# Graph attention layer on eight cores: the first token tile turned into two PSUM banks, its columns shared by VectorE and ScalarE

## The chip, the cores and the metric

One Trainium2 chip, one program on its 8 cores, each core with an eighth of the graphs. The metric is the device time of the slowest core in microseconds; lower is better. Before the change it is 294.2 us, the median of 3 runs (294.14 to 294.78).

## What is computed

128 graphs of 64 nodes with 512 features go through one transformer layer whose attention is masked by the graph's adjacency:

```
nx = layernorm(x) * ln1_g + ln1_b
q, k, v = nx @ Wq + bq, nx @ Wk + bk, nx @ Wv + bv        # 8 heads of 64
out = softmax(where(adj, q k^T / 8, -1e9)) v @ Wo + bo
x = x + out
nx = layernorm(x) * ln2_g + ln2_b
x + gelu(nx @ W1 + b1) @ W2 + b2                          # 512 -> 2048 -> 512
```

Everything is float32 to the outside.

## The kernel before, in words

A core holds 16 graphs, that is 1024 rows (tokens) of 512 features, handled as 8 sub-tiles m of 128 rows and as 2 tiles of 512 rows. A product of two float32 matrices is made of three float32r products of 512 columns: every operand is split into `hi` (rounded to float32r) and `lo` (the float32 value minus `hi`), and hi x hi, lo x hi and hi x lo are summed in PSUM.

Each engine runs its own list of operations, written out by hand, in order, and waits on semaphores. The change touches only the start, where the first four sub-tiles are normalised, turned and multiplied with Wv:

- **SyncE** loads x sub-tiles 0 and 1, the four chunks of Wv, x sub-tiles 2 and 3, then Wq, Wk and the rest, with nothing waited for in this part.
- **VectorE** takes the statistics of each row (`row_stats`, L885, `mean_and_variance`, L890 and L892), **GpSimd** makes 1/sqrt(var + eps) of them (`norm_power`, L465), and VectorE normalises (`normalise`, L899). The result is `z`, and z_ready counts it.
- **TensorE** turns z in four 128x128 pieces (`turn(m)`, L1241), into the bank `ps_zT` for even m and `ps_pT` for odd m.
- The turned rows are scaled by ln1_g and shifted by ln1_b while they are copied out of PSUM, piece by piece: `zT_full`. Sub-tile 0 is copied by VectorE (`full_zT0`, L908), the others by ScalarE (`full_zT`, L609). ScalarE then makes `zT_hi` from `zT_full` (`hi_zT`, L618) and VectorE makes `zT_lo` from both (`lo_zT`, L914).
- A weight chunk is split by ScalarE (`cut_hi`, L596) and by GpSimd (`cut_lo`, L471); the last chunk of Wv and two of Wq get their lo part from VectorE (L919).
- TensorE computes the four V units of tile 0 in `first_v(t)` (L1228): 12 products of 512 columns each, with `turn(t + 1)` between two of them. After them come the Q units (`unit`, L1169 to L1171), the K units, and then the rest of the layer.
- `warm_up(n)` (L1406) is a run of n dummy products on TensorE. There are 6 before the turning of the ln1 rows, 3 after it, and 9 after `turn(0)`.

In `first_v(0)` the products come in three passes of four chunks: z hi with weight hi, z lo with weight hi, z hi with weight lo. After that, in the list of VectorE, `lo_zT(0)` stands ahead of `row_stats(2)`:

```
row_stats(0); mean_and_variance(0); row_stats(1); normalise(0)
mean_and_variance(1); full_zT0(); normalise(1); lo_zT(0)
row_stats(2); mean_and_variance(2); cut_lo(V_CHUNK + KC - 1); normalise(2)
row_stats(3); mean_and_variance(3); lo_zT(1); normalise(3); lo_zT(2)
```

Of the kernel before, what the change touches and what calls it, by code (L numbers as in the profile page):

```python
# [21 lines left out]
ALU = mybir.AluOpType  # L22
# [11 lines left out]
SL = 4  # L34
# [10 lines left out]
WARM_UP = (9, 9)  # L45
# [31 lines left out]
def build_program():  # L77
# [27 lines left out]
    with ctx:  # L105
# [3 lines left out]
        def sem(name):  # L109
            return ctx.enter_context(nc.semaphore(name))  # L110
# [159 lines left out]
        zT_full_first = sem("zT_full_first")  # L270
# [55 lines left out]
        def normed(m):  # L326

            return z_next[:, m - SL, :] if SL <= m < SUBS else z[:, m % 2, :]

        def turned(m):  # L330

            return ps_zT[:, :, :] if m % 2 == 0 or m >= SUBS else ps_pT[:, :, :]

# [257 lines left out]
        def _(act):  # L591
# [19 lines left out]

            def hi_zT(m):
                hi, _, full = transposed_rows(m)
                if m == 0:
                    act.wait_ge(zT_full_first, KC)
                else:
                    act.wait_ge(zT_full_ready, KC * m)
                act.activation(hi, full, ACT.Copy).then_inc(zT_hi_ready, 1)  # L618
# [259 lines left out]
        def _(dve):  # L878
# [23 lines left out]
            def full_zT0():  # L902
                _, _, full = transposed_rows(0)
                g_col, beta_col = ln_cols(0)
                dve.wait_ge(zT_done, 1)
                dve.wait_ge(ln1_ready, 1)
                for c in range(KC):
                    dve.tensor_scalar(full[:, c, :], turned(0)[:, c, :], g_col[:, c:c + 1], beta_col[:, c:c + 1],  # L908
                                      ALU.mult, ALU.add).then_inc(zT_full_first, 1)

            def lo_zT(m):
                hi, lo, full = transposed_rows(m)
                dve.wait_ge(zT_hi_ready, m + 1)
                dve.tensor_tensor(lo, full, hi.bitcast(FP32), ALU.subtract).then_inc(zT_ready, 1)  # L914
# [128 lines left out]
            dve.wait_ge(cols_loaded, 16)  # L1043
# [122 lines left out]
        def _(pe):  # L1166
# [43 lines left out]
            def first_v(t, turn_at=None):  # L1210


                await_bank(("unit", t))
                own = slice(t * P, (t + 1) * P)
                passes = ((0, 0), (1, 0), (0, 1)) if t == 0 else ((0, 0), (0, 1), (1, 0))
                products = [(lhs, rhs, c) for lhs, rhs in passes for c in range(KC)]
                for k, (lhs, rhs, c) in enumerate(products):
                    if k == turn_at:
                        turn(t + 1)
                    if k == 0:  # L1220
                        pe.wait_ge(zT_hi_ready, t + 1)
                    if c == 0 and lhs == 1:
                        pe.wait_ge(zT_ready, t + 1)
                    if t == 0 and lhs == rhs:
                        pe.wait_ge(w_hi_ready, V_CHUNK + c + 1)
                    elif t == 0 and rhs == 1:
                        await_weight(pe, V_CHUNK + c)
                    ins = pe.matmul(ps_unit[t % 2][:, :], (zT_hi, zT_lo)[lhs][0][:, c, own], wv[rhs][:, c, :],  # L1228
                                    start=k == 0, stop=k == len(products) - 1)
                ins.then_inc(unit_done, 1)  # L1230

            def turn(m):

                pe.wait_ge(z_ready, m + 1)
                if m == 2:
                    pe.wait_ge(zT_full_first, KC)
                elif m > 2:
                    full = m - 1 if m < SUBS else m
                    pe.wait_ge(zT_full_ready, KC * (full - 1))
                for c in range(KC):  # L1240
                    ins = pe.transpose(turned(m)[:, c, :], normed(m)[:, c * P:(c + 1) * P], ident[:, :])  # L1241
                ins.then_inc(zT_done, 1)
# [62 lines left out]
            def first_hidden_pair():  # L1305

                for q, passes in ((0, ((0, 0), (1, 0))), (1, ((0, 0), (1, 0))), (0, ((0, 1),)), (1, ((0, 1),))):
                    for lhs, rhs in passes:
                        if lhs == 0 and rhs == 0:
                            await_bank(("hidden", q))  # L1310
                        if q == 0 and lhs == 0:
                            pe.wait_ge((zT_hi_ready, zT_ready)[rhs], SUBS + SL)
# [103 lines left out]
            first_v(0, 1)  # L1416
# [109 lines left out]
```

## Time and profile before

| what | value |
|---|---|
| median of 3 runs | 294.2 us |
| the profiled execution | 294.26 us |
| its longest core span, first to last instruction | 292.7 us (cores: 291.4 to 292.7) |
| what lies around the span | 294.26 - 292.7 = 1.56 us |
| TensorE busy | 284.5 us, 97% |
| VectorE, ScalarE, GpSimd busy | 166.2, 147.3, 156.7 us |
| mean granted TensorE clock | 0.999 to 1.000 on every core |

Times in a timeline count from the first instruction of the core that it is of. Where nothing else is said the core is core 7, one of the two slowest. PE is TensorE's matmul, DVE is VectorE, ACT is ScalarE, POOL is GpSimd. Matmuls overlap: of two rows of PE that follow each other, the starts tell how long one group holds the engine.

### The profile page before, as it was taken

To read this page: it belongs to the slowest core of one execution; us is meant where nothing else is said; L and a number is where in the kernel's file an instruction comes from. 1 tells how busy PE (TensorE), PEld (TensorE's weight loads), DVE (VectorE), ACT (ScalarE), POOL (GpSimd) and SP (SyncE) were. 2 spreads that over 40 slices of the span, in tenths; PEclk is the share of its full clock that TensorE was granted. 3 is DMA by queue.
4 is the path that set the end of the run, shared out by engine and by line. 5 is a ranking of instruction groups with operands and counts; after the bars stand their busy time and mean duration, and the time that the engine had idled before them with its cause. 6 is when DMAs were issued, how large, how long until landed. Compare 5 with 4: busy or idle time off the path is not lost.

```text
span 292.7 us, 5354 instructions; the slowest of 8 cores (291.4 to 292.7 us)
## 1 busy us (share of the span) xinstructions
PE 284.5 (97%) x1749; PEld 230.7 (79%) x1749; DVE 166.2 (57%) x264; ACT 147.3 (50%) x281; POOL 156.7 (54%) x128
## 2 busy tenths in 40 slices
PE   6899999999999999999999999999999999999995
PEld 5677888777877877778777888888888888888884
DVE  2647622576584647876689746574855644323233
ACT  2676369431476457658878527415235443333230
POOL 1634953992035005977750795998989995000000
PEclk9999999999999999999999999999999999999999
DMA  5999400004004000070497004050845300000003
GB/s 147 290 297 178 153 0 3 0 2 146 0 3 144 2 2 0 5 231 20 108 253 216 0 0 105 7 144 0 125 165 143 146 0 0 2 0 1 0 0 146
DMA packets 16299, 23.31 MB, mean 80 GB/s; under 512 B 1416, under 2 KB 8720, under 8 KB 16272
## 3 DMA queue, kind: packets, MB, share of 16 engines
q1 hardware_dynamic: 16256, 22.96, 28.1%
q8 instruction: 15, 0.25, 0.3%
q14 instruction: 12, 0.10, 0.1%
q10 hardware_dynamic: 16, 0.00, 0.0%
HBM read 20.86 MB, written 2.10 MB: 78 GB/s over the span
## 4 chain that ended last, share of the span: by engine, by line
PE 92%; ACT 2%; DMA 1%; issue 1%; DVE 1%; POOL 1%; DVEq 0%; ACTq 0%; POOLq 0%
PE ps_unit L1169 15%; PE ps_unit L1171 14%; PE ps_unit L1170 14%; PE ps_o L1170 5%; PE ps_o L1169 5%; PE ps_o L1171 5%; PE ps_pair L1169 5%; PE ps_pair L1170 4%; PE ps_pair L1171 4%; PE ps_pT L1170 2%; PE ps_pT L1169 2%; PE ps_pT L1171 2%; PE ps_zT L1241 2%; PE ps_o L1281 2%; PE ps_pair L1256 2%; PE ps_unit L1228 2%
## 5 line engine op out<-in xcount | busy, mean ns | idle before, releaser
L471 POOL TENSOR_TENSOR w_lo<-w_raw,w_hi 128x512 fp32r<-128x512 f32 x24 | 33.2, 1405 | 16.9 <-ACT w_hi L596 16.9
L490 POOL TENSOR_TENSOR left_raw<-left_raw,left_raw 128x512 f32<-128x512 f32 x24 | 34.7, 1452 | 13.2 <-DVE T_lo L994 9.6
L973 DVE TENSOR_TENSOR h_lo<-h,h_hi 128x512 fp32r<-128x512 f32 x24 | 23.7, 989 | 22.0 <-ACT h_hi L688 21.7
L513 POOL TENSOR_TENSOR left_part<-left_raw,left_part 128x512 fp32r<-128x512 f32 x20 | 27.3, 1389 | 7.9 <-ACT left_part L699 7.9
L688 ACT ACTIVATE h_hi<-h 128x512 fp32r<-128x512 f32 x23 | 14.6, 634 | 29.3 <-PE ps_o L1171 28.4
L465 POOL TENSOR_TENSOR rstd<-var_eps,neg_half 128x1 f32<-128x1 f32 x16 | 10.1, 631 | 34.0 <-DVE var_eps L892 34.0
L1171 PE MATMUL ps_o<-w_hi,h_lo 128*128 128x512 f32 x64 | 24.9, 389 | 0.0
L1169 PE MATMUL ps_o<-w_lo,h_hi 128*128 128x512 f32 x64 | 24.9, 389 | 0.0
L1170 PE MATMUL ps_o<-w_hi,h_hi 128*128 128x512 f32 x64 | 24.9, 389 | 0.0
L676 ACT ACTIVATE h<-h,cols_sb 128x512 f32<-128x512 f32 x16 | 11.5, 717 | 23.8 <-DVE h L1009 23.8
L699 ACT ACTIVATE left_part<-left_raw 128x512 fp32r<-128x512 f32 x20 | 11.6, 622 | 15.8 <-POOL left_raw L490 15.8
L973 DVE TENSOR_TENSOR h_lo<-snap,h_hi 128x512 fp32r<-128x512 f32 x8 | 5.9, 741 | 17.2 <-ACT h_hi L688 17.2
L885 DVE BATCH_NORM_STATS2 stats<-rows 128x6 f32<-128x512 f32 x16 | 11.0, 690 | 5.9 <-DMA rows<-x 5.1
L1171 PEld LDWEIGHTS ps_o<-w_hi,h_lo 128*128 128x128 f32 x64 | 12.0, 188 | 2.5
L1169 PEld LDWEIGHTS ps_o<-w_lo,h_hi 128*128 128x128 f32 x64 | 12.0, 188 | 2.5
L1170 PEld LDWEIGHTS ps_o<-w_hi,h_hi 128*128 128x128 f32 x64 | 12.0, 188 | 2.5
L596 ACT ACTIVATE w_hi<-w_raw 128x512 fp32r<-128x512 f32 x24 | 13.8, 625 | 0.0
L914 DVE TENSOR_TENSOR zT_lo<-zT_full,zT_hi 128x512 fp32r<-128x512 f32 x8 | 5.5, 692 | 14.3 <-ACT zT_hi L618 14.3
L609 ACT ACTIVATE yT_full<-ps_zT,cols_sb 128x128 f32<-128x128 f32 x32 | 12.1, 464 | 2.5 <-PE ps_zT L1241 2.4
L1169 PE MATMUL ps_unit<-zT_lo,wk_hi 128*128 128x512 f32 x32 | 13.1, 409 | 0.0
L1169 PE MATMUL ps_pair<-w_lo,h_hi 128*128 128x512 f32 x32 | 12.8, 399 | 0.3 <-DVE h_lo L973 0.2
L1169 PE MATMUL ps_unit<-zT_lo,wq_hi 128*128 128x512 f32 x32 | 12.8, 400 | 0.0
(186 smaller groups left out, 815.8 us busy)
## 6 DMA issues: line engine op xcount, KB each, us to landing
left_raw<-W SPq DMA_DIRECT2D x28, 256.0 KB, 4.6
w_raw<-W SPq DMA_DIRECT2D x16, 256.0 KB, 7.6
rows<-x SPq DMA_DIRECT2D x8, 256.0 KB, 8.5
w_raw<-W SPq DMA_DIRECT2D x2, 1024.0 KB, 5.7
out<-rows SPq DMA_DIRECT2D x8, 256.0 KB, 2.2
wv_raw<-Wv SPq DMA_DIRECT2D x4, 256.0 KB, 6.4
wq_raw<-Wq SPq DMA_DIRECT2D x4, 256.0 KB, 8.5
wk_raw<-Wk SPq DMA_DIRECT2D x4, 256.0 KB, 8.8
```

The source lines that it names most:

```text
L471: pool.tensor_tensor(lo, raw, hi.bitcast(FP32), ALU.subtract).then_inc(w_ready_pool, 1)
L490: pool.tensor_tensor(out[:, :, :], a[:, :, :], b[:, :, :], sign).then_inc(left_sums, 1)
L513: pool.tensor_tensor(lo[:, :, :], raw[:, :, :], hi[:, :, :].bitcast(FP32), ALU.subtract)\
L596: act.activation(hi, raw, ACT.Copy).then_inc(w_hi_ready, 1)
L609: act.activation(full[:, c, :], turned(m)[:, c, :], ACT.Identity, bias=beta_col[:, c:c + 1], scale=g_col[:, c:c + 1]).then_inc(zT_full_rea ...
L676: ins = act.activation(h_rows(r), h_rows(r), ACT.Gelu, bias=b1_col[:, c:c + 1])
L688: act.activation(h_hi[:, r % 2, :], h_rows(r), ACT.Copy).then_inc(late_h_hi_ready, 1)
L699: act.activation(hi[:, :, :], raw[:, :, :], ACT.Copy).then_inc(left_hi_ready, 1)
L973: dve.tensor_tensor(h_lo[:, q % 2, :], h_rows(q), h_hi[:, q % 2, :].bitcast(FP32), ALU.subtract)\
L1169: pe.matmul(ps, lhs_hi, rhs_lo, start=start, stop=False, skip_group_check=adds_on)
L1170: pe.matmul(ps, lhs_hi, rhs_hi, start=False, stop=False, skip_group_check=adds_on)
L1171: return pe.matmul(ps, lhs_lo, rhs_hi, start=False, stop=stop, skip_group_check=adds_on)
```

## The change

Sub-tiles 0, 2 and 3 are turned into two banks: pieces 0 and 1 as before, pieces 2 and 3 into a half of `ps_pair`. VectorE copies out pieces 0 and 1, ScalarE pieces 2 and 3. For sub-tile 0 both engines write `zT_hi` straight from PSUM in a first pass and `zT_full` in a second one, so that the copy that made `zT_hi` from `zT_full` is gone. VectorE may begin when half of the turning is done (`first_half_turned`). The 9 dummy products after `turn(0)` become 5. `first_v(0)` takes its products in another order, and `turn(1)` stands after two of them instead of one. In VectorE's list `lo_zT(0)` moves behind the statistics of sub-tile 2, and `lo_zT(1)` ahead of those of sub-tile 3.

```diff
-WARM_UP = (9, 9)
+WARM_UP = (9, 5)
...
+        def shared_turned(m, c):
+            if c < KC // 2:
+                return turned(m)[:, c, :]
+            return ps_pair[:, 1 - m % 2, (c - KC // 2) * P:(c - KC // 2 + 1) * P]
...
# ScalarE
                 act.wait_ge(zT_done, m + 1)
-                if m == 1:
-                    act.wait_ge(ln1_ready, 1)
+                if m in (2, 3):
+                    for c in range(KC // 2, KC):
+                        act.activation(full[:, c, :], shared_turned(m, c), ACT.Identity, bias=beta_col[:, c:c + 1],
+                                       scale=g_col[:, c:c + 1]).then_inc(zT_full_ready, KC // 2)
+                    return
...
+            def first_columns(out, done):
+                for c in range(KC // 2, KC):
+                    act.activation(out[:, c, :], shared_turned(0, c), ACT.Identity, bias=ln1_cols[:, KC + c:KC + c + 1],
+                                   scale=ln1_cols[:, c:c + 1]).then_inc(done, 1)
...
             cut_hi(V_CHUNK)
-            hi_zT(0)
+            act.wait_ge(ln1_ready, 1)
+            act.wait_ge(zT_done, 1)
+            first_columns(transposed_rows(0)[0], first_hi_act)
             for c in range(1, KC):
                 cut_hi(V_CHUNK + c)
+            first_columns(transposed_rows(0)[2], first_full_act)
             full_zT(1)
             hi_zT(1)
             out_unit(0, 0)
...
# VectorE
+            def first_columns(out, done):
+                for c in range(KC // 2):
+                    dve.tensor_scalar(out[:, c, :], shared_turned(0, c), ln1_cols[:, c:c + 1],
+                                      ln1_cols[:, KC + c:KC + c + 1], ALU.mult, ALU.add).then_inc(done, 1)
+            def shared_columns(m):
+                _, _, full = transposed_rows(m)
+                dve.wait_ge(zT_done, m + 1)
+                for c in range(KC // 2):
+                    dve.tensor_scalar(full[:, c, :], shared_turned(m, c), ln1_cols[:, c:c + 1],
+                                      ln1_cols[:, KC + c:KC + c + 1], ALU.mult, ALU.add).then_inc(shared_full_dve, 1)
...
             mean_and_variance(1)
-            full_zT0()
+            dve.wait_ge(ln1_ready, 1)
+            dve.wait_ge(first_half_turned, 1)
+            first_columns(transposed_rows(0)[0], first_hi_dve)
             normalise(1)
-            lo_zT(0)
+            first_columns(transposed_rows(0)[2], first_full_dve)
             row_stats(2)
             mean_and_variance(2)
+            lo_zT(0)
             cut_lo(V_CHUNK + KC - 1)
             normalise(2)
+            lo_zT(1)
             row_stats(3)
             mean_and_variance(3)
-            lo_zT(1)
+            shared_columns(2)
             normalise(3)
             lo_zT(2)
+            shared_columns(3)
...
# TensorE
-                passes = ((0, 0), (1, 0), (0, 1)) if t == 0 else ((0, 0), (0, 1), (1, 0))
-                products = [(lhs, rhs, c) for lhs, rhs in passes for c in range(KC)]
+                if t == 0:
+                    products = [(0, 0, c) for c in range(KC)] + [(0, 1, c) for c in range(KC - 1)]
+                    products += [(1, 0, c) for c in range(KC)] + [(0, 1, KC - 1)]
+                else:
+                    products = [(lhs, rhs, c) for lhs, rhs in ((0, 0), (0, 1), (1, 0)) for c in range(KC)]
...
                     if t == 0 and lhs == rhs:
                         pe.wait_ge(w_hi_ready, V_CHUNK + c + 1)
+                        if c < KC // 2:
+                            pe.wait_ge(first_hi_dve, c + 1)
+                        else:
+                            pe.wait_ge(first_hi_act, c - KC // 2 + 1)
...
-            first_v(0, 1)
+            first_v(0, 2)
```

The first number of a product says which part of z it takes, the second which part of the weight (0 hi, 1 lo), the third the chunk.

## Rows read from the trace of the kernel before

**Rows 1.** What TensorE waited for in the whole span: engine, tile, line, releaser.
```profile
PE ps_unit L1228 <- ACT zT_hi L618: 0.9, 3, 0.5
...
PE ps_pair L1169 <- DVE h_lo L973: 0.2, 1, 0.2
```

**Rows 2.** TensorE's timeline up to the first Q unit.
```profile
1.94 2.90 PE L1406 MATMUL ps_unit<-ident 128*128 128x128 f32 x12 [1.94 <-POOL ident L459]
...
7.86 0.63 PE L1241 MATMUL ps_zT<-ident,z 128*128 128x128 f32 x4 [1.30 <-DVE z L899]
8.33 2.17 PE L1406 MATMUL ps_unit<-ident 128*128 128x128 f32 x18
11.02 0.47 PE L1228 MATMUL ps_unit<-wv_hi,zT_hi 128*128 128x512 f32 x1 [0.52 <-ACT zT_hi L618]
...
14.64 0.71 PE L1228 MATMUL ps_unit<-wv_lo,zT_hi 128*128 128x512 f32 x2 [0.32 <-POOL wv_lo L471]
15.19 0.63 PE L1228 MATMUL ps_unit<-wv_hi,zT_hi 128*128 128x512 f32 x2
15.91 0.63 PE L1241 MATMUL ps_zT<-ident,z 128*128 128x128 f32 x4
...
19.02 0.70 PE L1228 MATMUL ps_unit<-wv_hi,zT_hi 128*128 128x512 f32 x2 [0.16 <-ACT zT_hi L618]
...
22.62 1.16 PE L1228 MATMUL ps_unit<-wv_hi,zT_hi 128*128 128x512 f32 x4 [0.17 <-ACT zT_hi L618]
...
25.45 0.39 PE L1169 MATMUL ps_unit<-zT_lo,wq_hi 128*128 128x512 f32 x1
```

**Rows 3.** Spans of three cores.
```profile
core 2: 292.2 us, clock 0.999
core 3: 292.5 us, clock 1.000
...
core 7: 292.7 us, clock 1.000
```

**Rows 4.** Core 2: VectorE's statistics of sub-tile 2, TensorE's second V and first Q unit.
```profile
11.32 0.70 DVE L885 BATCH_NORM_STATS2 stats<-rows 128x6 f32<-128x512 f32 x1 [0.70 <-DMA rows<-x]
...
14.01 0.63 PE L1228 MATMUL ps_unit<-wv_hi,zT_hi 128*128 128x512 f32 x2
...
24.42 0.39 PE L1169 MATMUL ps_unit<-zT_lo,wq_hi 128*128 128x512 f32 x1
```

**Rows 5.** Core 3: the same statistics and its first Q unit.
```profile
11.57 0.69 DVE L885 BATCH_NORM_STATS2 stats<-rows 128x6 f32<-128x512 f32 x1 [0.31 <-DMA rows<-x]
...
25.09 0.39 PE L1169 MATMUL ps_unit<-zT_lo,wq_hi 128*128 128x512 f32 x1
```

**Rows 6.** VectorE's timeline, columns of sub-tile 0, statistics of sub-tile 2, `cut_lo` of chunk 3.
```profile
8.67 1.36 DVE L908 TENSOR_SCALAR zT_full<-ps_zT,ln_cols 128x128 f32<-128x128 f32 x4 [0.61 <-PE ps_zT L1241]
...
11.47 0.69 DVE L885 BATCH_NORM_STATS2 stats<-rows 128x6 f32<-128x512 f32 x1
...
12.66 0.69 DVE L919 TENSOR_TENSOR wv_lo<-wv_raw,wv_hi 128x512 fp32r<-128x512 f32 x1
```

**Rows 7.** ScalarE's timeline.
```profile
10.13 0.63 ACT L618 ACTIVATE zT_hi<-zT_full 128x512 fp32r<-128x512 f32 x1 [2.39 <-DVE zT_full L908]
10.67 1.66 ACT L596 ACTIVATE wv_hi<-wv_raw 128x512 fp32r<-128x512 f32 x3
12.23 1.49 ACT L609 ACTIVATE zT_full<-ps_pT,ln_cols 128x128 f32<-128x128 f32 x4
```

**Rows 8.** GpSimd's timeline, lo parts of Wv chunks 1 and 2.
```profile
11.43 1.28 POOL L471 TENSOR_TENSOR wv_lo<-wv_raw,wv_hi 128x512 fp32r<-128x512 f32 x1 [1.44 <-ACT wv_hi L596]
...
12.66 1.83 POOL L471 TENSOR_TENSOR wv_lo<-wv_raw,wv_hi 128x512 fp32r<-128x512 f32 x1
```

**Rows 9.** Stretches of 3 us: length, busy (count) by engine, granted clock, DMA share, GB/s.
```profile
2.00:5.00 3.00, 3.00 (x14) 2.75 (x14) 0.00 (x0) 1.21 (x2) 0.00 (x0) 1.00 0.64 199
...
8.00:11.00 3.00, 2.50 (x22) 2.32 (x22) 2.02 (x7) 0.87 (x2) 1.78 (x2) 1.00 1.01 290
```

More of the change, by code:

```diff
@@ L269, in build_program @@
         zT_full_ready = sem("zT_full_ready")
-        zT_full_first = sem("zT_full_first")
+        first_half_turned = sem("first_half_turned")
+        first_hi_dve = sem("first_hi_dve")
+        first_hi_act = sem("first_hi_act")
+        first_full_dve = sem("first_full_dve")
+        first_full_act = sem("first_full_act")
+        shared_full_dve = sem("shared_full_dve")
         zT_hi_ready = sem("zT_hi_ready")
@@ L610, in full_zT @@
                                    scale=g_col[:, c:c + 1]).then_inc(zT_full_ready, 1)
+            def first_columns(out, done):
+                for c in range(KC // 2, KC):
+                    act.activation(out[:, c, :], shared_turned(0, c), ACT.Identity, bias=ln1_cols[:, KC + c:KC + c + 1],
+                                   scale=ln1_cols[:, c:c + 1]).then_inc(done, 1)
             def hi_zT(m):
                 hi, _, full = transposed_rows(m)
[L614 to L617, printed above, removed]
+                act.wait_ge(zT_full_ready, KC * m)
+                if m in (2, 3):
+                    act.wait_ge(shared_full_dve, KC // 2 * (m - 1))
                 act.activation(hi, full, ACT.Copy).then_inc(zT_hi_ready, 1)
@@ L900, in normalise @@
                                   ALU.mult).then_inc(z_ready, 1)
[L902 to L909, printed above, removed]
+            def first_columns(out, done):
[8 more added lines that the diff above has]
+                                      ln1_cols[:, KC + c:KC + c + 1], ALU.mult, ALU.add).then_inc(shared_full_dve, 1)
             def lo_zT(m):
                 hi, lo, full = transposed_rows(m)
-                dve.wait_ge(zT_hi_ready, m + 1)
+                if m in (2, 3):
+                    dve.wait_ge(shared_full_dve, KC // 2 * (m - 1))
+                if m == 0:
+                    dve.wait_ge(first_full_dve, KC // 2)
+                    dve.wait_ge(first_hi_dve, KC // 2)
+                    dve.wait_ge(first_full_act, KC // 2)
+                    dve.wait_ge(first_hi_act, KC // 2)
+                else:
+                    dve.wait_ge(zT_hi_ready, m)
                 dve.tensor_tensor(lo, full, hi.bitcast(FP32), ALU.subtract).then_inc(zT_ready, 1)
@@ L1219, in first_v @@
                         turn(t + 1)
-                    if k == 0:
-                        pe.wait_ge(zT_hi_ready, t + 1)
+                    if t and k == 0:
+                        pe.wait_ge(zT_hi_ready, t)
                     if c == 0 and lhs == 1:
@@ L1225, in first_v @@
                         pe.wait_ge(w_hi_ready, V_CHUNK + c + 1)
+                        if c < KC // 2:
+                            pe.wait_ge(first_hi_dve, c + 1)
+                        else:
+                            pe.wait_ge(first_hi_act, c - KC // 2 + 1)
                     elif t == 0 and rhs == 1:
@@ L1235, in turn @@
                 if m == 2:
-                    pe.wait_ge(zT_full_first, KC)
+                    pe.wait_ge(first_full_dve, KC // 2)
                 elif m > 2:
@@ L1239, in turn @@
                     pe.wait_ge(zT_full_ready, KC * (full - 1))
+                    if m in (SL, SL + 1):
+                        pe.wait_ge(shared_full_dve, KC // 2 * (m - 3))
                 for c in range(KC):
-                    ins = pe.transpose(turned(m)[:, c, :], normed(m)[:, c * P:(c + 1) * P], ident[:, :])
+                    ins = pe.transpose(shared_turned(m, c) if m in (0, 2, 3) else turned(m)[:, c, :],
+                                       normed(m)[:, c * P:(c + 1) * P], ident[:, :])
+                    if m == 0 and c == KC // 2 - 1:
+                        ins.then_inc(first_half_turned, 1)
                 ins.then_inc(zT_done, 1)
@@ L1311, in first_hidden_pair @@
                         if q == 0 and lhs == 0:
-                            pe.wait_ge((zT_hi_ready, zT_ready)[rhs], SUBS + SL)
+                            pe.wait_ge((zT_hi_ready, zT_ready)[rhs], SUBS + SL - 1 + rhs)
                         for k in range(KC // 2):
```

## The prediction

> **What bounds the kernel now.** I read the list of TensorE's waits first, since it is busy for 97% of the span. In the whole run it waits only in the first 23 us, but for one 0.2 us wait late in the feed-forward part [rows 1]. So I read the timeline of the start next: the reader is to see that the first product with Wv starts at 11.02, and that from there to the first Q unit at 25.45 the engine needs 14.43 us for 48 products and three turnings [rows 2]. The last two units show the pace: the unit from 22.62 to 25.45 is 2.83 us for 12 products, about 0.23 each after the start-up; the unit from 19.02 to 22.62 is 3.60 with a turning in it, of which 0.34 is wait, so 3.2 to 3.26 undisturbed [rows 2]. 2.83 + 3 x 3.2 = 12.4, so some 2 us of the 14.43 are waits.
>
> Third, the other cores. The time is the slowest core's, so a gain on core 7 alone is worth nothing once another core is the last. First Q unit to end of span: core 2 292.2 - 24.42 = 267.8, core 3 292.5 - 25.09 = 267.4, core 7 292.7 - 25.45 = 267.25 [rows 2 to 5]. Although these cores reach the first Q unit up to 1 us apart, the rest takes the same within 0.5 us. I conclude that a shift of the first Q unit is carried to the end in full.
>
> Fourth, who feeds the start: rows 6 to 8 on core 7, and the statistics of x sub-tile 2 elsewhere. Core 2 and core 3 have to wait for that transfer, until 11.32 and 11.57, while on core 7 VectorE comes to it at 11.47 without a wait [rows 4 to 6].
>
> **The change on core 7.** *First product.* Now: the turning starts at 7.86, VectorE's four pieces 8.67 to 10.03, then hi 10.13 to 10.76, product 11.02 [rows 2, 6, 7]. The pass through `zT_full` goes: the hi pieces come from PSUM. No row shows that write from PSUM to float32r; the nearest are the float32 pieces, 0.32 apart on VectorE (1.36 for four, the last one 0.40) and 0.35 on ScalarE (1.49 for four) [rows 6, 7]. From below it can cost nothing less than that, from above 0.63 for a whole hi copy; I take the pieces. VectorE starts after the second piece, near 8.4, so hi piece 0 is there near 8.8. The 9 dummies took 2.17 us for 18 passes, 0.12 each, so 5 end near 9.5 [rows 2]. The first product starts at 9.5 instead of 11.02: 1.5 us earlier, and the dummies set it.
>
> *Weights.* ScalarE's two hi pieces run 8.6 to 9.4, then hi of Wv chunks 1 to 3 at 0.54 apart [rows 7]: ready near 9.9, 10.45, 11.0 instead of 11.3, 11.8, 12.3. GpSimd's lo parts follow at 1.28 each [rows 8]: chunk 1 at 11.3, chunk 2 at 12.55, instead of 14.5 (12.66 + 1.83).
>
> *lo of sub-tile 0.* It was done at 11.55, ahead of the statistics that start at 11.47. Now it stands behind them. From the statistics to the next operation is 12.66 - 11.47 = 1.19 [rows 6]. VectorE: hi pieces to 9.15, normalise(1), full pieces to 10.9, statistics and what follows to 12.1, then lo. GpSimd is then in chunk 2 until 12.55. Rows 6 and 8 show what this does: with VectorE's 0.69 subtraction beginning at the same 12.66, GpSimd's took 1.83 instead of 1.28. I let lo end 0.55 after GpSimd: 13.1. The Trainium skill, SBUF — State Buffer, "Who interferes with whom", says that of a VectorE instruction with two SBUF inputs and a GpSimd one the first issued keeps the shared ports for the whole instruction. The trace agrees with 1.83 against 1.28; without any such block the lo would be ready near 12.8 and unit 1 on this core 0.3 earlier, which does not reach the slowest core.
>
> *The new order.* Behind the wait for chunk 2 stand now 6 products (itself, four with z lo, chunk 3 lo) where 2 stood. After chunk 2 (12.55) and lo (13.1) the four z lo products start at 13.25; with the last one that is 5 x 0.23, so unit 1 starts at 14.4. Now it starts at 15.19 [rows 2]: 0.8 of the 1.5 is left, the rest is wait inside unit 0.
>
> *Units 1 to 3.* normalise(2) waits for GpSimd's power behind chunk 2, some 1.3 to 1.9 us earlier than now, and no longer holds up turn(2) (now 15.91, with unit 1's first two products over at about 15.65). Turn(2) ends near 15.45. ScalarE has two pieces (0.8), VectorE two (0.72) but only after lo of sub-tile 1 and the statistics of sub-tile 3 at 1.19: 16.8. hi(2) 16.9 to 17.55, product at 17.7, where TensorE would be free at 17.6. Of the 0.35 wait at 19.02 (unit 1 started at 15.19, 3.2 long with 0.27 for z) some 0.1 remains. For unit 3: output of unit 1, hi of Wq chunk 0 and two pieces bring hi(3) to 20.5, TensorE comes at 20.9. Unit 3 then ends at 20.9 + 2.83 = 23.7 against 25.45. **Core 7 gains 1.75, to 290.95.**
>
> **The change on cores 2 and 3.** Here the statistics cannot start before the transfer: 11.32 on core 2, 11.57 on core 3 [rows 4, 5]. 1.19 later comes lo, 0.69 long by the same-shaped row 12.66 [rows 6], then 0.15 to TensorE: products with z lo from 13.35 and 13.6, unit 1 at 14.5 and 14.75. On core 2 it starts at 14.01 now [rows 4], so unit 1 comes 0.5 *later* there. Only the units after it gain: 14.5 + 3.2, hi(2) near 17.6, then 17.75, 20.95, and the first Q unit at 23.8 against 24.42, a gain of 0.6: 292.2 - 0.6 = 291.6. Core 3: 14.75, 18.0, 21.2, first Q unit 24.05 against 25.09, a gain of 1.05: 291.45. The late lo costs nothing on core 7 only because wv_lo chunk 2 covers it; without that cover it costs 0.5.
>
> **The sum.** Slowest core 292.7 becomes 291.6, set by core 2: -1.1. On the profiled 294.26 this gives 293.1; the median of 294.2 is 0.06 lower, which I neglect. The added semaphore waits on TensorE and the turn into two banks have no row of their own: the turn is four transposes as before, 0 from below, and from above 0.1 for each of 3 turnings.
>
> **Rivals.**
> *A, the full gain.* Sub-tile 2 of x lands by 10.9 on all cores and every core does as core 7: -1.75, and at best, with no wait left before unit 2 and 3, -1.95: 292.3 to 292.5. For it: core 7, where it had landed by 11.47. Against it: two cores waited for it [rows 4, 5].
> *B, the gain is swallowed in unit 0.* If the transfer lands 0.5 later still on the last core, or hi(2) and hi(3) come as late as they do now after their turnings, core 2's 0.6 falls to 0.1 and core 3's to 0.5. Result -0.1 to -0.5: 293.8 to 294.1. For it: lo is now chained to the transfer; against it: the shared pieces take 0.7 out of the chain turn, copy, hi.
> *C, slower, by the clock.* The dummies run at 0.24 us each pass at first (12 in 2.90) and at 0.12 later (18 in 2.17), twice as fast [rows 2], although the granted clock is recorded as 1.00, that is 2.4 GHz, in both stretches [rows 9]. The change takes 8 passes away and leaves TensorE about 1.6 of the 3.8 us from 9.5 to 13.3 without work. If it fell to the slow pace, each 512-column product would cost 0.23 more; the 1.1 is gone after 5 products, and a whole slow unit (12) gives 2.8 - 1.1 = +1.7: 295.9. Against it: TensorE idled from 6.55 to 7.86 and was at the fast pace afterwards. The Trainium skill, TensorE: Matmul & The Clock Gate, Part 1, says that the array starts at half clock and keeps full clock only while it is busy; by that rule this rival would be what happens if the new gaps count as idle. Its time is the one just worked out.
> *D, no change:* something behind the first Q unit absorbs the shift. Against it stand the equal remainders of three cores.
>
> **Chances.** Forecast (-0.7 to -1.5) 0.52; A 0.22; B 0.17, about a third of it beyond -0.5; C 0.05; D 0.04. Likeliest time 293.1. Two in ten are left out by 292.2 to 293.8: it holds the forecast and A, and the better part of B. What a measurement can tell from no change is 0.2%, 0.6 us, so under 293.6 counts as faster: forecast, A and a bit of B, 0.77; within it the rest of B and D, 0.17; slower C, 0.06.
>
> **What the new profile would show.** First product near 9.5 on core 7; unit 1 at 14.4 on core 7 and 14.5 to 14.8 on cores where VectorE waits for x in front of the statistics; waits for hi before units 2 and 3 gone or under 0.15; first Q unit near 23.7; remainder to the end 267.2 to 267.8 on each core; gain largest on the cores that were slowest, and the cores closer together. It is wrong if the remainder grows, if lo of sub-tile 0 is ready well before 13 on cores 0 to 3, or if products of 512 columns show up 0.45 apart.

## The result and the profile after

The changed kernel takes 293.67 us in the median of 22 runs, the kernel before 294.62 in 22 runs beside it: a ratio of 0.9973 [0.9961, 0.9986], a gain of about 0.8 us (0.4 to 1.15). Of the two profiled executions, before took 294.26 and this one 293.43. So it is faster. The change of 1.1 that was forecast still lies within this interval, but the time of 293.67 lies 0.57 above the 293.1 forecast. Two of the 22 runs of either kernel fell into a slow state, with about 333 us and a lower granted clock on one die; the ratio leaves them out, and the medians of the other 20 are 293.60 and 294.52.

The spans of the two longest cores after, and of cores 2 and 7 (span, mean granted TensorE clock):

```profile
core 1: 291.8 us, clock 1.000
core 2: 290.7 us, clock 1.000
...
core 4: 291.5 us, clock 1.000
...
core 7: 291.2 us, clock 0.998
```

Core 7 fell from 292.7 to 291.2, core 2 from 292.2 to 290.7 [rows 3]. The slowest is core 1 now; it had 291.7 before and has gained nothing in this execution. TensorE's timeline on core 1, which answers to [rows 2]:

```profile
7.04 0.41 PE L1290 MATMUL ps_zT<-ident,z 128*128 128x128 f32 x2 [0.76 <-DVE z L921]
...
7.51 1.28 PE L1458 MATMUL ps_unit<-ident 128*128 128x128 f32 x10
8.54 0.48 PE L1275 MATMUL ps_unit<-wv_hi,zT_hi 128*128 128x512 f32 x1
9.92 0.47 PE L1275 MATMUL ps_unit<-wv_hi,zT_hi 128*128 128x512 f32 x1 [0.90 <-ACT wv_hi L607]
...
12.49 0.47 PE L1275 MATMUL ps_unit<-wv_lo,zT_hi 128*128 128x512 f32 x1 [0.29 <-POOL wv_lo L482]
...
13.41 1.15 PE L1275 MATMUL ps_unit<-wv_hi,zT_lo 128*128 128x512 f32 x4 [0.45 <-DVE zT_lo L949]
14.40 0.39 PE L1275 MATMUL ps_unit<-wv_lo,zT_hi 128*128 128x512 f32 x1
14.63 0.62 PE L1275 MATMUL ps_unit<-wv_hi,zT_hi 128*128 128x512 f32 x2
...
17.84 0.62 PE L1275 MATMUL ps_unit<-wv_hi,zT_hi 128*128 128x512 f32 x2
...
21.03 1.09 PE L1275 MATMUL ps_unit<-wv_hi,zT_hi 128*128 128x512 f32 x4
...
23.77 0.39 PE L1209 MATMUL ps_unit<-zT_lo,wq_hi 128*128 128x512 f32 x1
```

The reader is to see three things. The dummies end at 8.8 and the first product starts there or just before. Unit 0 then has three waits: 0.90 for hi of chunk 1, 0.29 for lo of chunk 2, 0.45 for lo of z. Units 1, 2 and 3 start 3.2 us apart, with no wait ahead of them, where [rows 2] had 0.16 and 0.17. The first Q unit starts at 23.77.

The engines that feed it, on the same core: VectorE, ScalarE and GpSimd (answers to [rows 6 to 8]):

```profile
7.56 0.73 DVE L927 TENSOR_SCALAR zT_hi<-ps_zT,ln_cols 128x128 fp32r<-128x128 f32 x2 [0.32 <-PE ps_zT L1290]
8.21 1.26 DVE L921 TENSOR_SCALAR z<-rows,moments,rstd 128x512 f32<-128x512 f32 x1
...
11.15 0.69 DVE L907 BATCH_NORM_STATS2 stats<-rows 128x6 f32<-128x512 f32 x1 [1.04 <-DMA rows<-x]
...
12.55 0.72 DVE L949 TENSOR_TENSOR zT_lo<-zT_full,zT_hi 128x512 fp32r<-128x512 f32 x1 [0.16 <-issue]
```

```profile
7.77 0.81 ACT L629 ACTIVATE zT_hi<-ps_pair,ln_cols 128x128 fp32r<-128x128 f32 x2 [0.20 <-PE ps_pair L1290]
9.04 1.97 ACT L607 ACTIVATE wv_hi<-wv_raw 128x512 fp32r<-128x512 f32 x3 [0.47 <-DMA wv_raw<-Wv]
```

```profile
7.91 1.28 POOL L482 TENSOR_TENSOR wv_lo<-wv_raw,wv_hi 128x512 fp32r<-128x512 f32 x1
9.81 2.53 POOL L482 TENSOR_TENSOR wv_lo<-wv_raw,wv_hi 128x512 fp32r<-128x512 f32 x2 [0.63 <-ACT wv_hi L607]
```

Two hi pieces from PSUM take 0.73 on VectorE and 0.81 on ScalarE. VectorE waits for x sub-tile 2 and lo of z sub-tile 0 starts 1.40 after the statistics, at 12.55. The normalise of sub-tile 1 ran 1.26 here, from 8.21 to 9.47, where that of sub-tile 0 takes 0.55; GpSimd's lo part, issued at 7.91, was over at 9.19. The Trainium skill, SBUF — State Buffer, "Who interferes with whom", says that in its 2-port modes, which `tensor_scalar` can enter, VectorE contends with GpSimd, and that whichever issues first has the shared pair for its whole instruction while the other is blocked. The trace agrees in its order: VectorE, second here, ended 0.28 after GpSimd (1.26 against 0.55).

The first Q unit starts between 23.35 and 23.92 on the eight cores (mean 23.57), where before it was 24.13 to 25.49 (mean 24.77). Core 7 is the last (before, core 5 with 25.49 and core 7 with 25.45 were):

```profile
8.21 2.28 PE L1458 MATMUL ps_unit<-ident 128*128 128x128 f32 x10
...
10.21 0.75 PE L1275 MATMUL ps_unit<-wv_hi,zT_hi 128*128 128x512 f32 x2
...
14.78 0.62 PE L1275 MATMUL ps_unit<-wv_hi,zT_hi 128*128 128x512 f32 x2
...
23.92 0.39 PE L1209 MATMUL ps_unit<-zT_lo,wq_hi 128*128 128x512 f32 x1
```

Its dummies, ten passes, took 2.28 us where core 1's took 1.28. From the first Q unit to the end of the span it is 267.2 to 267.4 on six cores, but 291.8 - 23.77 = 268.0 on core 1 and 268.1 on core 4.

From the start of the statistics of sub-tile 2, that is from the landing of its transfer, to the first Q unit it is 12.6 to 12.7 us on all eight cores (23.77 - 11.15 = 12.62 on core 1, 23.35 - 10.73 = 12.62 on core 2). Before the change it was 13.1 to 14.0. So the start of every core now hangs on that transfer, which landed between 10.7 and 11.3. The longer rest on core 1 is one wait. The list of its waits from 24 us on has a single one of TensorE, and the chain of that stretch shows where it comes from:

```profile
PE ps_zT L1290 <- DVE z L921: 0.6, 1, 0.6
```

```profile
121.97 6.59 DMA left_raw<-W
...
128.70 2.55 POOL left_raw L501 x2
...
132.67 0.96 POOL rstd L476
...
133.73 1.45 DVE z L921
...
135.43 0.63 PE ps_zT L1290 x4
```

A weight transfer lands late, GpSimd's sums wait for it, and the power for the next normalisation is queued behind the sums. On core 4 the same transfer was waited for until 128.32, and TensorE waited 0.5.

### The profile page after: what moved, and what is told of

Its sections match the earlier page's. It is cut to its first block, busy times and chain, and to the rows that moved or that the text cites. A ratio compares the mean times of both kernels' runs of the same rounds, so it can differ in the third digit from the quotient of the medians.

```text
span 291.8 us, 5355 instructions; the slowest of 8 cores (290.6 to 291.8 us)
## 1 busy us (share of the span) xinstructions
PE 283.3 (97%) x1741; PEld 229.8 (79%) x1741; DVE 171.5 (59%) x268; ACT 147.1 (50%) x280; POOL 155.9 (53%) x128
## 4 chain that ended last, share of the span: by engine, by line
PE 89%; DMA 5%; POOL 2%; DVE 1%; SPq 1%; issue 1%; DVEq 0%; POOLq 0%
PE ps_unit L1209 14%; PE ps_unit L1211 13%; PE ps_unit L1210 13%; PE ps_o L1209 5%; PE ps_o L1211 5%; PE ps_o L1210 5%; PE ps_pair L1209 5%; PE ps_pair L1211 4%; PE ps_pair L1210 4%; PE ps_unit L1275 3%; PE ps_pT L1209 2%; PE ps_pT L1211 2%; PE ps_pT L1210 2%; DMA rows<-x 2%; DMA left_raw<-W 2%; PE ps_o L1333 1%
## 5 line engine op out<-in xcount | busy, mean ns | idle before, releaser
L1008 DVE TENSOR_TENSOR h_lo<-h,h_hi 128x512 fp32r<-128x512 f32 x24 | 24.8, 1034 | 21.6 <-ACT h_hi L707 21.3
L1209 PE MATMUL ps_unit<-zT_lo,wk_hi 128*128 128x512 f32 x32 | 13.1, 410 | 0.0
L1209 PE MATMUL ps_unit<-wo_lo,oT_hi 128*128 128x512 f32 x32 | 12.5, 392 | 0.0
```

The lines of the kernel that those rows point to most:

```text
L1008: dve.tensor_tensor(h_lo[:, q % 2, :], h_rows(q), h_hi[:, q % 2, :].bitcast(FP32), ALU.subtract)\
L1209: pe.matmul(ps, lhs_hi, rhs_lo, start=start, stop=False, skip_group_check=adds_on)
```

## The experiments

**How they are read.** A median of the slowest core out of eight scatters by about as much as these effects. So three numbers stand for each kernel: the ratio to the kernel before, run beside it; the mean span of the full-clock cores, those whose mean granted clock stayed at 0.997 or more in that run; and in how many runs it lay below 0.997 on some core. Drawing the runs again at random moves such a mean span by about 0.1, an estimate from their scatter. Over all runs the kernel before has 292.11 and 28 of 116 runs (32 of 928 core records), the changed kernel 291.00 and 11 of 37 (13 of 296).

| kernel | ratio to before | time | mean span of full-clock cores | runs with a core below 0.997 |
|---|---|---|---|---|
| changed, first 22 runs | 0.9973 [0.9961, 0.9986] | 293.67 | 291.0 | in 6 of 20 |
| changed, again | 0.9955 [0.9937, 0.9972] | 293.37 | 290.95 | in 0 of 6 |
| changed, third time | 0.9967 [0.9949, 0.9984] | 293.40 | 290.99 | in 5 of 11 |
| changed, power ahead of sums | 0.9975 [0.9952, 0.9999] | 293.5 | 290.95 | in 4 of 11 |
| before, power ahead of sums | 0.9982 [0.9967, 0.9996] | 294.24 | 292.01 | in 4 of 12 |
| lo ahead of the statistics | 1.0016 [0.9997, 1.0034] | 294.78 | 292.32 | in 6 of 12 |
| lo behind the statistics alone | 0.9993 [0.9977, 1.001] | 294.32 | 291.55 | in 5 of 11 |
| x sub-tile 2 ahead of the last Wv chunk | 0.9998 [0.9979, 1.0017] | 294.61 | 291.47 | in 10 of 12 |
| nine dummies instead of five | 0.9967 [0.9947, 0.9988] | 293.75 | 291.28 | in 1 of 11 |
| old order of products | 1.0054 [1.0036, 1.0072] | 296.24 | 291.64 | in 12 of 12 |
| old order, gaps filled | 0.9992 [0.9971, 1.0013] | 293.95 | 291.77 | in 2 of 11 |
| sub-tiles 2 and 3 by ScalarE alone | 0.9989 [0.997, 1.0009] | 294.33 | 291.83 | in 4 of 11 |
| hi through the full copy | 1.001 [0.9989, 1.003] | 294.17 | 291.43 | in 6 of 12 |
| changed, gaps filled | 0.9963 [0.9949, 0.9977] | 293.37 | 291.04 | in 1 of 6 |
| gaps filled, again | 0.9966 [0.9954, 0.9979] | 293.53 | 291.14 | in 2 of 11 |
| gaps filled, power ahead of sums | 0.9956 [0.9941, 0.9972] | 293.27 | 291.09 | in 1 of 10 |

**The late wait.** First theory: part of the gain is lost in the wait at 133 us, since GpSimd's sums stand ahead of the power. The changed kernel again, then with the two swapped, then the kernel before with them swapped:

> The changed kernel once more, beside the other three. Theory T (the early gain of about 1.5 us on the last core is partly lost in a late wait: turn(13) waits for z behind GpSimd's sums(0), which wait for the left_raw transfer, on a core that differs from run to run): 0.6 to 1.0 us faster than the kernel before, and in the profile at least one core with a wait of 0.3 to 0.6 us of TensorE for z near 135 us, while first Q units start at 23.3 to 24.0. Rival R (the forecast was right and only the runs scatter): 1.1 to 1.5 us faster and no such core.

> The changed kernel with GpSimd's power for sub-tile 13 ahead of sums(0) instead of behind them; its input is ready at 125.75 on core 1 of the changed kernel, before sums(0) begin at 128.70. Theory T: the wait near 135 us is gone on every core, spans differ from the first Q unit by 267.2 to 267.5 everywhere, and the time is 0.3 to 0.6 us under the changed kernel's, that is 1.1 to 1.5 us under the kernel before. Rival R (the late wait has no part in the time, since other scatter such as a lower clock sets the last core): within 0.2 us of the changed kernel.

> The kernel before with the same move of the power alone. In its profile only the leading cores 0 to 2 had the late transfer, and one waited 0.2 us, while the last cores 5 and 7 had 2 us to spare. Theory T: 0 to 0.2 us faster than the kernel before, since the cores it helps aren't the last. Rival R2 (the late wait costs both kernels alike, so it can't explain why the gain is smaller than forecast): 0.3 to 0.6 us faster, like in the changed kernel.

```diff
-            sums(0)
             norm_power(SUBS + SL + 1)
+            sums(0)
```

GpSimd on core 1 with the swap:

```profile
126.06 0.55 POOL L476 TENSOR_TENSOR rstd<-var_eps,neg_half 128x1 f32<-128x1 f32 x1 [1.38 <-DVE var_eps L914]
126.67 4.44 POOL L501 TENSOR_TENSOR left_raw<-left_raw,left_raw 128x512 f32<-128x512 f32 x3
```

The power is over at 126.6 instead of 133.6 and the wait is gone. But the full-clock cores of the changed kernel measure 290.95, with and without the swap, in the same group. The kernel before gains 0.1 by it on these cores (its ratio alone would say 0.5, with an interval from 0.1 to 1.0). The repeated kernel was 1.3 us faster than before, as the rival had it and more than this theory allowed, and no core of its profile waited there. Its longest cores, 1 and 5 with 291.9, are those on which the transfer of sub-tile 2 landed last. VectorE and TensorE on core 1 of that execution:

```profile
11.67 0.69 DVE L907 BATCH_NORM_STATS2 stats<-rows 128x6 f32<-128x512 f32 x1 [2.24 <-DMA rows<-x]
```

```profile
24.57 0.39 PE L1209 MATMUL ps_unit<-zT_lo,wq_hi 128*128 128x512 f32 x1
```

The late wait is an event of single cores in single executions, not a standing loss. This theory fell.

**The place of lo.** In the changed kernel, lo of sub-tile 0 goes back ahead of the statistics; later it goes between them and the mean:

> The changed kernel with lo_zT(0) ahead of the statistics of sub-tile 2, as in the kernel before. It tests the step that chains lo to the transfer of x. Theory of the prediction: lo is ready 0.5 to 0.8 us earlier on the cores that wait for x in front of the statistics, unit 1 starts 0.3 to 0.7 earlier there; normalise(2) and the statistics of sub-tile 3 come later by as much and take some of it back before unit 2. Net 0 to 0.5 us faster than the changed kernel. Rival: the order doesn't matter, because the wait moves to turn(2) in full; within 0.1 us, or slower by up to 0.3.

```diff
+            lo_zT(0)
             row_stats(2)
             mean_and_variance(2)
-            lo_zT(0)
```

It cost 1.3 us (291.00 to 292.32), where 0 to 0.5 faster was expected and at most 0.3 slower by the rival. VectorE and TensorE on core 1 of that kernel:

```profile
11.75 1.36 DVE L949 TENSOR_TENSOR zT_lo<-zT_full,zT_hi 128x512 fp32r<-128x512 f32 x1 [0.91 <-ACT zT_full L629]
13.03 0.68 DVE L907 BATCH_NORM_STATS2 stats<-rows 128x6 f32<-128x512 f32 x1
...
14.21 0.69 DVE L954 TENSOR_TENSOR wv_lo<-wv_raw,wv_hi 128x512 fp32r<-128x512 f32 x1
```

```profile
15.05 0.47 PE L1275 MATMUL ps_unit<-wv_lo,zT_hi 128*128 128x512 f32 x1 [0.63 <-DVE wv_lo L954]
15.36 0.63 PE L1275 MATMUL ps_unit<-wv_hi,zT_hi 128*128 128x512 f32 x2
...
16.22 0.41 PE L1290 MATMUL ps_zT<-ident,z 128*128 128x128 f32 x2 [0.23 <-DVE z L921]
```

The lo waits 0.91 for ScalarE's full pieces, runs into GpSimd's chunk 2 and takes 1.36 instead of 0.72, and holds up the statistics (13.03 against 11.15), lo of chunk 3, for which TensorE waits 0.63, and normalise(2), for which it waits again. On all eight cores the statistics start at 12.4 to 13.4, against 10.7 to 11.3. Behind the statistics, the lo fills a time in which GpSimd ends its chunk and loses nothing.

> The changed kernel with lo_zT(0) between the statistics of sub-tile 2 and their mean and variance. lo is then blocked by GpSimd's chunk 2 until 12.3 and ready near 12.9 instead of 13.27 on core 1: unit 1 starts 0.3 earlier; normalise(2) comes 0.5 later and holds turn(2) by 0.2, the shared pieces of sub-tile 2 come 0.5 later and hold unit 2 by 0.3 to 0.4. Theory of the walk through the queues: the mean span is 0.1 to 0.4 longer than the changed kernel's. Rival (lo alone counts): 0.2 to 0.3 shorter.

```diff
             row_stats(2)
+            lo_zT(0)
             mean_and_variance(2)
-            lo_zT(0)
```

This costs 0.5 (291.55), somewhat more than the 0.1 to 0.4 expected. Counted from the statistics, on core 1, lo starts 0.82 later instead of 1.40, but the mean 1.43 later instead of 0.80, and GpSimd's power and normalise(2) wait for the mean.

**The transfer.** Theory: sub-tile 2 of x is late on nearly all cores, so it should be loaded ahead of the last Wv chunk.

> The changed kernel with x sub-tile 2 loaded ahead of the last chunk of Wv. In the changed kernel's profile seven of eight cores wait for that transfer in front of the statistics, until 10.7 to 11.3 us, and lo of sub-tile 0 follows 1.2 us and its own 0.7 later, on core 1 at 13.27, with 5 products behind it. If that chain sets the end of unit 0, lo comes up to 0.6 us earlier, held by GpSimd's chunk 2 (ends 12.3): unit 1 starts 0.2 to 0.5 earlier and the mean span of the cores falls by 0.2 to 0.4 us under the changed kernel's 291.0. Rival: hi of the last chunk, now landing 0.7 later, becomes the wait: 0 or up to 0.3 slower.

```diff
-            for c in range(KC):
+            for c in range(KC - 1):
                 load_wv(c)
-            for n in range(2, SL):
-                load_x(n)
+            load_x(2)
+            load_wv(KC - 1)
+            load_x(3)
```

VectorE, ScalarE and TensorE on core 1:

```profile
10.50 0.69 DVE L908 BATCH_NORM_STATS2 stats<-rows 128x6 f32<-128x512 f32 x1 [0.27 <-DMA rows<-x]
```

```profile
12.02 0.63 ACT L608 ACTIVATE wv_hi<-wv_raw 128x512 fp32r<-128x512 f32 x1 [1.81 <-DMA wv_raw<-Wv]
```

```profile
12.89 0.47 PE L1276 MATMUL ps_unit<-wv_hi,zT_hi 128*128 128x512 f32 x1 [1.23 <-ACT wv_hi L608]
```

The statistics start 0.65 earlier, and the last chunk of Wv is now what TensorE waits for: 1.23. It is 0.5 slower (291.47), where 0.2 to 0.4 faster was expected, and the clock fell in a quarter of the core records (25 of 96). The theory fell; the DMA engines are busy without a pause (share 1.05 from 8 to 11 us on core 1 of the changed kernel, 319 GB/s), so one transfer's gain is the next one's loss. How early the transfers land as a whole stays untested.

**The parts alone.** Nine dummies, as before the change (the constant is `(9, 9)` instead of `(9, 5)`); the order as before; sub-tiles 2 and 3 by ScalarE alone and in one bank; hi of sub-tile 0 through the full copy (there VectorE also takes its two full pieces ahead of normalise(1), so the place of that step changes with it):

> The changed kernel with 9 dummy products after the first turning instead of 5. The prediction held that the dummies set the first product (8 more passes at 0.11 to 0.12: 0.9 us later). If this reaches the end: 0.5 to 0.9 us slower than the changed kernel. Rival: unit 0 ends by lo of sub-tile 0, and the first product only waits longer afterwards (0.9 us for hi of chunk 1 on core 1): within 0.15 us in the mean span of the cores, with the first product near 9.5 and unit 1 at the same 14.2 to 14.8.

> The changed kernel with the products of unit 0 in the old order: hi by hi, z lo by weight hi, z hi by weight lo. Lo of sub-tile 0 comes at 13.1 to 13.4 us, so 8 products stand behind it instead of 5: unit 1 starts 0.6 to 0.7 us later, and the mean span of the cores grows by 0.4 to 0.7. Rival (the new order is neutral or bad, as 6 products behind the wait for chunk 2 instead of 2 suggest): within 0.2 us or faster.

```diff
-                    products = [(0, 0, c) for c in range(KC)] + [(0, 1, c) for c in range(KC - 1)]
-                    products += [(1, 0, c) for c in range(KC)] + [(0, 1, KC - 1)]
+                    products = [(lhs, rhs, c) for lhs, rhs in ((0, 0), (1, 0), (0, 1)) for c in range(KC)]
```

> The changed kernel with sub-tiles 2 and 3 turned into one bank each and copied out by ScalarE alone, as in the kernel before. hi(2) and hi(3) then come some 0.5 to 0.7 us later than with two engines, where TensorE has 0.3 to 0.6 us to spare: waits of 0.1 to 0.4 us before units 2 and 3 come back, mean span 0.3 to 0.7 us longer than the changed kernel's. Rival (sharing is worth nothing, since VectorE's pieces wait behind the statistics of sub-tile 3): within 0.15 us.

```diff
-                if m in (2, 3):
-                    for c in range(KC // 2, KC):
-                        act.activation(full[:, c, :], shared_turned(m, c), ACT.Identity, bias=beta_col[:, c:c + 1],
-                                       scale=g_col[:, c:c + 1]).then_inc(zT_full_ready, KC // 2)
-                    return
...
-            shared_columns(2)
             normalise(3)
             lo_zT(2)
-            shared_columns(3)
...
-                    ins = pe.transpose(shared_turned(m, c) if m in (0, 2, 3) else turned(m)[:, c, :],
+                    ins = pe.transpose(shared_turned(m, c) if m == 0 else turned(m)[:, c, :],
```

> The changed kernel with the hi part of sub-tile 0 made from the full one by one copy of ScalarE, as in the kernel before, the columns still shared by both engines. The first product comes 0.7 to 1.0 us later and hi of Wv chunks 1 to 3 come 0.6 later. The prediction gave this part 1.5 us at the first product, of which 0.8 reached unit 1. If lo of sub-tile 0 sets the end of unit 0 (it hangs on the transfer of x), nearly nothing of it counts: 0 to 0.3 us slower in the mean span. Rival, as predicted for core 7: 0.6 to 0.8 slower.

```diff
-            first_columns(transposed_rows(0)[0], first_hi_act)
+            first_columns(transposed_rows(0)[2], first_full_act)
+            act.wait_ge(first_full_dve, KC // 2)
+            act.wait_ge(first_full_act, KC // 2)
+            act.activation(transposed_rows(0)[0], transposed_rows(0)[2], ACT.Copy).then_inc(first_hi_act, 1)
...
```

By the full-clock cores (each less 291.00) the dummies are worth 0.3, the order 0.65, the sharing 0.8, hi from PSUM 0.4. Only the order lies in the range expected for it; the dummies and hi from PSUM came out between the expectation and its rival, and the sharing above the 0.3 to 0.7. With ScalarE alone, TensorE on core 1 shows the two steps that sharing removes:

```profile
18.25 0.70 PE L1264 MATMUL ps_unit<-wv_hi,zT_hi 128*128 128x512 f32 x2
...
21.86 1.17 PE L1264 MATMUL ps_unit<-wv_hi,zT_hi 128*128 128x512 f32 x4 [0.15 <-ACT zT_hi L630]
```

Unit 2 starts at 18.25 and unit 3 at 21.86, where the changed kernel has 17.84 and 21.03. The parts and the moved lo together (0.3 + 0.65 + 0.8 + 0.4 + 1.3 = 3.45) are more than the whole change (1.1): each was taken out alone, the rest then waits elsewhere, and they do not add up.

**The clock.** The old order costs 2.4 us by the ratios (1.0054 against 0.9973), but only 0.65 on the full-clock cores. TensorE on core 1 of that kernel, then its stretches of 3 us (as [rows 9]):

```profile
11.53 0.47 PE L1274 MATMUL ps_unit<-wv_hi,zT_hi 128*128 128x512 f32 x1 [0.56 <-ACT wv_hi L607]
13.50 2.05 PE L1274 MATMUL ps_unit<-wv_hi,zT_lo 128*128 128x512 f32 x4 [1.51 <-DVE zT_lo L949]
15.35 1.91 PE L1274 MATMUL ps_unit<-wv_lo,zT_hi 128*128 128x512 f32 x4
17.05 1.05 PE L1274 MATMUL ps_unit<-wv_hi,zT_hi 128*128 128x512 f32 x2
```

```profile
9.00:12.00 3.00, 1.97 (x8) 1.00 (x7) 1.95 (x4) 2.38 (x6) 2.80 (x3) 1.00 1.13 296
12.00:15.00 3.00, 1.50 (x4) 1.24 (x5) 2.70 (x7) 2.00 (x5) 0.59 (x2) 0.55 1.11 291
15.00:18.00 3.00, 3.00 (x9) 2.22 (x8) 0.96 (x4) 0.60 (x1) 0.55 (x1) 0.50 0.82 280
18.00:21.00 3.00, 3.00 (x15) 2.61 (x14) 1.44 (x4) 1.44 (x3) 0.00 (x0) 0.81 1.04 330
```

After 1.5 us without work the granted clock is 0.55 and then 0.50, which is 1.2 GHz, and four products take 1.85 us (13.50 to 15.35), where they take 0.99 in the changed kernel (13.41 to 14.40). Two edits test whether the gap is the cause: dummies into it, and into the smaller gaps of the changed kernel's unit 0 (their result is overwritten by unit 1).

> The old order of the products of unit 0, as in the run with that order alone, with two dummy products before the second product and six in the 1.5 us gap before the first product with z lo. It separates the two parts of that run's 2.4 us: theory C says that the clock falls make 1.7 of it (47 of 96 core records had a low clock) and the three more products behind lo 0.67. Then: nearly no low clocks, mean span of the cores 291.6 to 291.8, time 294.0 to 294.3. Rival (the order costs all of it by itself): 295.5 or more.

> The changed kernel with five dummy products put into TensorE's gaps of unit 0: three before the second product, one before the third with weight lo, one before the first with z lo. In 6 of 20 runs of the changed kernel a core has a mean granted clock of 0.993 to 0.998 or less and the time is 294.7, in the other 14 it is 293.4. Theory C (gaps of TensorE in unit 0 now and then let the clock fall to half for 2 to 3 us, which costs 1.3 us in those runs): the low clocks become rarer than 1 run in 10 and the mean time falls to 293.4 to 293.5. Rival (the falls have nothing to do with the gaps, they come in the kernel before as well): still 2 to 4 runs in 10 with such a core, mean time 293.7 to 293.9, or worse if the dummies delay unit 0.

> The kernel with dummy products in the gaps of unit 0 again. Theory C: 0 or 1 run of some 12 with a low clock, mean time 293.3 to 293.5, that is 0.2 to 0.4 under the changed kernel's mean beside it. Rival: as many low clocks as beside it.

> Fillers and GpSimd's power for sub-tile 13 ahead of sums(0). Neither delays anything, so it should be the fastest or equal to the filler version: mean time 293.2 to 293.4, no wait of TensorE for z near 135 us on any core. Rival: the move costs as much as it gives, within 0.1 us of the filler version.

> The changed kernel again, beside the one with fillers. Theory C: 2 to 5 of some 12 runs have a core with a mean clock below 0.997 and stand about 1.3 us above the others; those without stand at 293.3 to 293.5. Rival: none or one such run, as in the first repetition, and the difference to the filler version is under 0.1 us.

```diff
                         turn(t + 1)
+                    if t == 0:
+                        fill({1: 3, 6: 1, 7: 1}.get(k, 0))
...
+            def fill(n):
+
+                for _ in range(n):
+                    pe.matmul(ps_unit[1][:, 0:P], ident[:, :], ident[:, :], start=True, stop=True)
```

The old order has `{1: 2, 4: 6}` in that place. Its core 1 then:

```profile
11.91 1.50 PE L1283 MATMUL ps_unit<-ident 128*128 128x128 f32 x12
13.37 1.15 PE L1276 MATMUL ps_unit<-wv_hi,zT_lo 128*128 128x512 f32 x4
```

```profile
12.00:15.00 3.00, 3.00 (x20) 2.65 (x19) 2.73 (x7) 2.08 (x6) 0.74 (x2) 1.00 0.98 259
```

The records below 0.997 fall from 47 of 96 to 2 of 88, the ratio from 1.0054 to 0.9992, and the full-clock cores stay where they were (291.64, 291.77). So the gap lowers the clock, and of the 2.4 us of the old order some 1.8 (1.0054 less 0.9992) are the clock; the mean span of the slowest core falls by the same 1.8, from 294.49 to 292.65. In the changed kernel itself the same dummies brought the runs with a lowered clock from 11 of 37 to 4 of 27 and the mean time from 293.67 to 293.47. That is no proof that the clock cost the 0.2: the mean span of the slowest core is the same, 291.89 and 291.91, and the 0.2 lies in what is around the span, 1.78 and 1.56. Runs with a lowered clock stood 0.9 above the others over all runs of the changed kernel, not the 1.3 expected. Whether dummies pay in the changed kernel stays open. The kernel with the gaps filled and the power ahead of the sums has the lowest time of all, 293.27, and can't be told from the changed kernel.

In one of these profiles, of the changed kernel with its gaps filled, the slowest core is 293.9 long for another reason. VectorE on core 4:

```profile
13.00 0.69 DVE L907 BATCH_NORM_STATS2 stats<-rows 128x6 f32<-128x512 f32 x1 [4.08 <-DMA rows<-x]
```

The transfer is there 1.85 us later than on core 1 of the changed kernel, TensorE waits 2.90 for a chunk of Wv, and its clock is at 0.50 from 12 to 15.

## Where the prediction's mechanism held and where its sum missed

**First product.** From the first dummy to the first product [rows 2] had 2.69 us (8.33 to 11.02); the forecast made it 1.2, to 9.5 on core 7. Core 1 has 1.03 (7.51 to 8.54): right, and the dummies set it. Four more of them cost only 0.3 in the span, since the waits behind absorb the rest. Core 7 has 2.00 (8.21 to 10.21), since its ten passes took 0.23 each, near the pace of the first twelve in [rows 2], and not 0.12. The 0.8 too much was mostly made up by unit 1 (14.78 against 14.4), as the waits in unit 0 take it in.

**Hi from PSUM.** Taken at the price of the float32 pieces, 0.32 to 0.35 apart; measured 0.73 and 0.81 for two. Right. Its worth alone is 0.4.

**lo of sub-tile 0.** "Chained to the transfer": right, and on all eight cores, as the equal 12.6 to 12.7 us from the statistics to the first Q unit show. The forecast for core 2 held 23.8 - 11.32 = 12.48 for this stretch. Its term of 1.19 from the statistics to lo measured 1.40 (12.55 - 11.15): I took it from VectorE's next subtraction, which did not wait for anything. Unit 1 starts at 14.22 to 14.78, against 14.4 to 14.8 forecast. Wrong is the sentence that "without that cover it costs 0.5". I compared the new place of lo with the old time of its old place. In the changed kernel the old place costs 1.3, since lo waits there for ScalarE's full pieces and then runs into GpSimd's chunk 2.

**The new order.** I read it as a loss, six products behind a wait instead of two. Of the two operands that several products wait for, lo of z (13.3) comes last and lo of chunk 2 (12.3) before it. The old order puts all eight remaining products behind it and leaves 1.5 us empty. The new order is worth 0.65 by itself and the clock on top.

**Units 1 to 3.** Forecast 17.7 and 20.9 for units 2 and 3 and 23.7 for the first Q unit on core 7, 23.8 on core 2: core 7 has 17.98, 21.20 and 23.92, core 1 17.84, 21.03 and 23.77. The waits ahead of units 2 and 3 are gone. Right within 0.3. Core 2 has 23.35, and that it is ahead of its 23.8 is luck: its transfer landed at 10.73 and not at 11.32 again.

**The sum.** This is the step that missed: "Slowest core 292.7 becomes 291.6, set by core 2: -1.1. On the profiled 294.26 this gives 293.1". It stands on three things: the level, the change of the slowest core, and that what lies around the span stays as it is.

*The level* is the largest miss. The single profiled execution lay 0.36 below the median of 294.62 that more runs gave, and I took it for the level; the 0.06 of rounding adds to it. The same -1.1 on 294.62 would have said 293.5.

*The slowest core* went from 293.04 to 291.89 in the mean of all runs, a fall of 1.15 against the 1.1 forecast. That it fits so well is partly luck. It is not core 2 that sets it: that core went from 292.2 to 290.7, the longest in the profile was core 1, on which a late transfer cost 0.6, and in the repeated profile it was the two on which x sub-tile 2 landed at 11.66 and 11.67. Their first Q units, at 24.57 and 24.58, are 0.5 later than the last one forecast, 24.05 on core 3. In runs in which no core's clock fell, the slowest core gained 1.28 (292.91 to 291.63). The clock takes 0.13 back, since it fell in 11 of 37 runs of the changed kernel, at 0.90 us each in time, where before it was 28 of 116 at 0.53; with so few runs this 0.13 is not clear of zero.

*Around the span* the forecast kept 1.56 us without a reason. Over all runs it is 1.59 before and 1.78 after, so 0.19 of the slowest core's gain did not reach the time, and this is clear of the scatter (0.13 to 0.26).

Together the time fell by 1.28 - 0.13 - 0.19 = 0.96 (294.63 to 293.67 in the mean), and 293.1 + 0.06 + 0.36 - 0.18 + 0.13 + 0.19 = 293.66. The terms were found after the result, so this agreement proves nothing. Within the single profiled execution the remainder of 267.2 to 267.8 held on six cores and was 268.0 and 268.1 on the two that a late transfer hit.

**Rival C.** I priced the clock as all or nothing, at 0.05. It is neither: it falls on single cores in part of the runs of both kernels. Against it I had set that TensorE idled from 6.55 to 7.86 and was fast afterwards, but the products from 13.5 on in the old order are 0.46 apart after a gap of 1.5 in which the stretch before was already only 1.97 of 3.00 busy. That "products of 512 columns show up 0.45 apart" was the right sign to name, and it did show, in some records. The Trainium skill, TensorE: Matmul & The Clock Gate, "HAM oscillation — how this bites in real kernels", tells of a kernel whose products fall to half clock after each wait for a transfer; the trace agrees, here after a wait for VectorE, with 0.50 after the gap and 1.00 with the dummies in it.

**Open.** What lies in the 0.19 around the span is not known; no row of a profile covers it. It is 1.54 to 1.56 in the four groups of runs with dummies in the gaps and 1.64 to 1.8 in those of the changed start without them (in the old order 1.56 with and 1.72 without); why was not tested. Why a given gap lowers the clock in one execution and not in another was not settled either.

## What to carry to other kernels

A gap of the engine that bounds the kernel can cost twice, once as a wait and once as a lower clock behind it: dummies in the gap tell the two apart. Judge an order of work by how much is queued behind the operand that comes last, and price a moved step against what its old place would cost in the new kernel, not in the old one. Take the level from the median of many runs, not from the one that was profiled, the difference from the profile, and read effects below 1 us from the mean over the cores, as the slowest of eight scatters by that much.

## What the runs showed of the hardware

The ten dummy passes of cores 5 and 7 ran at half the pace of the others' (2.34 and 2.28 us against 1.28) while the granted clock of that stretch was recorded as 1.00, so early in a program the record doesn't show the pace. The lowered clock came after a stretch that was only partly idle (1.97 of 3.00 us busy, then 1.5 us without work), and stayed until some 18.5 us. The same transfer can land 1.85 us later on one core in one execution (statistics at 13.00 against 11.15), and such single events set the slowest of eight cores.
